# Moved weight splits, two waits removed, and router matmuls spread one tile per unit, in a two-layer attention and mixture-of-experts kernel

### What does this kernel compute?

```python
def attention(h, Wq, Wk, Wv, Wo):          # 8 query heads, 4 key/value heads, width 128, causal
    q, k, v = heads(h @ Wq), heads(h @ Wk), heads(h @ Wv)
    q, k = rotate(q), rotate(k)            # q * cos + rotate_half(q) * sin
    attn = softmax(where(causal, -inf, q @ k.T / sqrt(128)))
    return merge_heads(attn @ v) @ Wo

def mixture(x, scale, gate_w, gate_b, mlp1_w, mlp1_b, mlp2_w, mlp2_b):   # 16 experts, 4 chosen
    t = x * rsqrt(mean(x * x) + 1e-5) * scale
    vals, idx = top_k(t @ gate_w.T + gate_b, 4)
    route = scatter(softmax(vals), idx)
    for e in range(16):
        h = t @ mlp1_w[e].T + mlp1_b[e]
        s = swiglu(h)                      # the linear half is clipped to the constant 7
        acc += route[e] * (s @ mlp2_w[e].T + mlp2_b[e])
    return x + acc

x = x + attention(layernorm(x), ...)
x = x + mixture(layernorm(x), ...)         # its output is the kernel's
```

### What was edited?

In the last head group the splits of the second, third and fourth group of up weights go to later or earlier steps, the wait of GpSimd on `mix_normed` before the fourth split and before its fifth addition to `x` are taken out. In the last mixture the transposes and lowerings of batch 1 move one unit earlier, and the router matmuls go from two tiles in each of units 22 to 25 to one tile in each of units 20 to 27.

```diff
--- before.py
+++ after.py
@@ -1866,12 +1866,11 @@
                         split_gate()
                     if n == ("moments", 0):
                         split_up(0)
-                    if n == ("root", 0):
+                    if n == ("root", 1):
                         split_up(1)
-                    if n == ("root", 1):
+                    if n == ("turn", 0):
                         split_up(2)
                     if n == ("turn", 1):
-                        pool.wait_ge(mix_normed, 2)
                         split_up(3)
                     if what == "project" and n == (0, 0):
                         split_weights_of(g + 2)
@@ -1879,8 +1878,6 @@
                         add_rotation(*n, slot_of(n[1]), rotations(g, *n))
                     if what == "close":
                         b, _, half = BLOCKS[n]
-                        if last and n == NB // B:
-                            pool.wait_ge(mix_normed, 1)
                         xs = t.x[:, b * TB + half * QB:b * TB + half * QB + QB, :]
                         pool.wait_ge(out_taken, from_one(g * NB + (n + 1)))
                         pool.wait_ge(added, from_one(g * NB + n))
@@ -2280,8 +2277,8 @@
         AGGREGATE_AT, VALUE_AT, GUESS_AT, ROOT_AT, SECOND_AT = 4, 5, 6, (7, 8, 9), 10
         ROWS_AT = {11 + i: range(TB + 2 * i, TB + 2 * i + 2) for i in range(TB // 2)}
         TURN_WEIGHT_AT = {3: 0, 5: 1, 36: 2, 38: 3}
-        TURN_AT, LOWER_AT = {15: 2, 19: 3}, {16: 2, 20: 3}
-        GATE_AT = {22 + i: range(TB + 2 * i, TB + 2 * i + 2) for i in range(TB // 2)}
+        TURN_AT, LOWER_AT = {14: 2, 18: 3}, {15: 2, 19: 3}
+        GATE_AT = {20 + i: TB + i for i in range(TB)}
         BIAS_AT, TOP_AT, MARK_AT, ASK_AT, POWERS_AT, WEIGH_AT = 28, 28, {29: 0, 30: 1}, 31, 32, 33
         INPUT_AT = {2 + i: QT + i for i in range(QT)} | {20 + i: TB + i for i in range(TB)}
 
@@ -2495,8 +2492,7 @@
                 if n in TURN_AT:
                     turn_in(TURN_AT[n])
                 if n in GATE_AT:
-                    for tile in GATE_AT[n]:
-                        gate(tile)
+                    gate(GATE_AT[n])
                 if n in TURN_WEIGHT_AT:
                     turn_weight(TURN_WEIGHT_AT[n])
                 down(n)
```

### What did one profiled run look like?

The page is one execution under the profiler, slowest core; times in us unless marked ns, Lnnn a source line. Parts: engine busy times, 40 slices in busy tenths (PEclk is TensorE's granted clock), DMA queues, the critical chain, the costliest instruction groups (busy, mean ns, idle before and its releaser), DMA issues.

```text
span 961.3 us, 17522 instructions
## 1 busy us (share of the span) xinstructions
PE 895.2 (93%) x6208; PEld 582.2 (61%) x6208; DVE 725.9 (76%) x1499; ACT 619.7 (64%) x1251; POOL 360.8 (38%) x401
## 2 busy tenths in 40 slices
PE   2689999999999999998799999999999999999998
PEld 1313222322232223455688989988988899889897
DVE  7789999999999998758655555555465556797877
ACT  3258888888888888644755556465555555365765
POOL 5700000000000010121676769386929694147422
PEclk9779999999999999999799999999999999999999
DMA  2410111111000000000000000000000003000000
GB/s 69 136 56 24 34 54 40 39 35 34 23 18 24 20 1 11 8 1 18 1 1 1 1 17 2 2 1 17 1 1 2 1 1 89 1 1 12 12 12 12
DMA packets 23375, 20.10 MB, mean 21 GB/s; under 512 B 5177, under 2 KB 17441, under 8 KB 23289
## 3 DMA queue, kind: packets, MB, share of 16 engines
q1 hardware_dynamic: 23288, 18.99, 6.7%
HBM read 14.26 MB, written 4.59 MB: 20 GB/s over the span
## 4 chain that ended last, share of the span: by engine, by line
PE 63%; DVE 21%; POOL 7%; issue 4%; ACT 2%; DMA 2%; SPq 0%; DVEq 0%; POOLq 0%; ACTq 0%
DVE halves L831 14%; PE a_sum L2231 9%; PE summed L1045 7%; PE m_down L2487 6%; PE score_bank L1032 5%; PE a_turn L2216 4%; PE max_bank L992 4%; PE max_bank L1005 3%; PE a_scores L1734 3%; PE a_scores L1735 3%; PE a_scores L1736 3%; POOL a_rotated L1828 2%; POOL a_crossed L1826 2%; PE m_hid L2305 2%; PE m_hid L2307 2%
## 5 line engine op out<-in xcount | busy, mean ns | idle before, releaser
L956 ACT ACTIVATE probs<-score_bank 128x512 f32<-128x512 f32 x512 | 267.5, 601 | 74.5 <-PE score_bank L1032 74.3
L831 DVE TENSOR_REDUCE halves<-max_bank 128x2 f32<-128x1024 f32 x256 | 298.5, 1219 | 11.6 <-PE max_bank L992 9.5
L2231 PE MATMUL a_sum<-a_v,a_turned 128*128 128x128 f32 x1152 | 165.4, 281 | 2.4 <-ACT a_turned L2091 1.5
L1761 ACT ACTIVATE a_probs<-a_scores,a_lowest 128x896 f32<-128x896 f32 (+7 forms) x128 | 94.9, 742 | 106.9 <-DVE a_lowest L1756 106.0
L2231 PEld LDWEIGHTS a_sum<-a_v,a_turned 128*128 128x128 f32 x1152 | 145.7, 193 | 3.5 <-ACT a_turned L2091 2.1
L992 PE MATMUL max_bank<-k_stack,q_stack 48*128 48x512 bf16 x512 | 117.9, 398 | 25.2 <-DVE halves L831 24.4
L1045 PE MATMUL summed<-probs,v_tile 128*32 128x512 f32 x1024 | 138.1, 612 | 0.0
L1032 PE MATMUL score_bank<-q_stack,k_stack 50*128 50x512 bf16 x512 | 132.4, 385 | 3.2 <-ACT probs L956 2.2
L1756 DVE TENSOR_REDUCE a_lowest<-a_scores 128x1 f32<-128x896 f32 (+7 forms) x128 | 96.3, 755 | 31.4 <-PE a_scores L1738 30.4
L754 POOL COPY v_tile<-values 128x128 f32<-128x128 f32 x16 | 4.7, 295 | 303.6 <-PE summed L1045 303.4
L992 PEld LDWEIGHTS max_bank<-k_stack,q_stack 48*128 48x128 bf16 x512 | 25.2, 93 | 124.7 <-DVE halves L831 110.5
(11 more groups left out here) (343 smaller groups left out, 1622.9 us busy)
## 6 DMA issues: line engine op xcount, KB each, us to landing
rope<-in_rope SPq DMA_DIRECT2D x8, 256.0 KB, 3.0
rope<-in_L_ffn_mlp_w SPq DMA_DIRECT2D x8, 256.0 KB, 4.8
q_parts<-l_q_parts SPq DMA_DIRECT2D x2, 768.0 KB, 4.8
k_parts<-l_k_parts SPq DMA_DIRECT2D x2, 768.0 KB, 6.4
q_stack<-q_parts SPq DMA_DIRECT2D x30, 48.0 KB
k_stack<-k_parts SPq DMA_DIRECT2D x30, 48.0 KB
x<-in_L_attn_x SPq DMA_DIRECT2D x2, 512.0 KB, 4.2
q_stack<-shift SPq DMA_DIRECT2D x64, 2.0 KB
```

The source lines that it names most:

```text
L831: dve.reduce_max(halves[:, u % 2, half, :].rearrange("p (x t) -> p x t", x=2)[:, :, qt], max_bank[place % RING][:, :, :], AX_X).then_inc(f ...
L956: act.activation(probs[:, step % PROBS, x, :], score_bank[e % SCORES][:, :], ACT.Exp, scale=SCALE0).then_inc(prob_ready, 1)
L1761: act.activation(probs[:, k % 2, c, 0:row_width(n)], row_of(n), ACT.Exp, bias=lowest[:, n % 8:n % 8 + 1], accum_out=weight[:, k % 4, c:c + ...
L2231: last_use = pe.matmul(sum_bank[:, c * P:(c + 1) * P], turned[:, m % SLOTS, i * P:(i + 1) * P], v[:, b, first + i, q, :], start=(first + i ...
```

### What were the times without the change?

| what | value |
|---|---|
| measured time, median of 3 (lowest to highest) | 963.35 us (962.23 to 965.38) |
| the profiled execution's own time | 963.35 us |
| span of its profile | 961.3 us |
| PE busy | 895.2 us (93%) |
| DVE busy | 725.9 us (76%) |
| ACT busy | 619.7 us (64%) |
| POOL busy | 360.8 us (38%) |
| PE busy in 850 to 930 us | 79.97 of 80 us, granted clock 1.00 |
| PE busy in 818 to 850 us | 30.27 of 32 us, granted clock 1.00 |
| DVE attention output L2013, last before the fifth addition of GpSimd in the last group | starts at 819.64 us, takes 0.69 us |
| DVE L425 in the preparation of batch 0 | 820.45 us, takes 0.17 us |
| PE transposes L119 in the preparation of batch 0 | 824.28 and 827.65 us |

### What was predicted before the run?

TensorE was taken to bound the kernel where the change acts (busy 79.97 of 80 us); 963.35 + 3.0 (mixture) + 1.0 (last head group) = 967.35 us, predicted as 967.3 us, range 965.0 to 970.0.

### Did it help?

The kernel now needs 0.73% more time.

The changed kernel takes 970.91 us (median of 6 runs, 969.53 to 972.38) against 963.79 us of the kernel before (median of 6 runs, 962.23 to 965.38): a ratio of 1.0073, 95% interval 1.0056 to 1.0089, or 7.1 us slower. The profiled execution took 971.26 us, its span is 969.1 us.

The account below looks back on a forecast made before the run.

Parts of the forecast that it names:

- the stalls of the mixture: Last mixture: TensorE stalls ahead of batch 1's first transpose and the first router matmuls, 3.0 us lost together.
- the hold of VectorE by GpSimd: Last head group: GpSimd's addition and two splits, back to back, delay VectorE's small operations and rows by 2 to 3 us.
- The mixture, forecast 3.0 us: Last mixture: units 20 and 21 still to do when the lowering ends, 2 x 1.59 - 0.16 = 3.0 us lost.
- The first stall: Last mixture: batch 1's first transpose, asked one unit earlier, still waits for GpSimd's normalised rows; TensorE stalls some 1.6 us.
- Spreading the router matmuls: Last mixture: router tiles spread over eight units remove no matmul and leave their sum as it is.
- The last head group, forecast 1.0 us: Last head group: VectorE delayed 2 to 3 us, about 1 us of it free, some 1 us lost on TensorE.
- about 1 us of slack ahead of the transposes is free: Last head group: about 1 us of VectorE's 2 to 3 us delay costs TensorE nothing.
- The way to the other side: VectorE, relieved of a split, gains about 1 us of idle time from 818 to 850; neither stall appears: 962.3 us.

### Why was the prediction wrong?

The forecast was slower, 967.3 us with a range up to 970.0; measured were 970.91 us against 963.79 us, 7.1 us slower (5.4 to 8.6 us by the ratio's interval). The direction was right, and so were the stalls of the mixture and the hold of VectorE by GpSimd; what the hold costs TensorE was put at less than half of what it is, since its slack was taken at the wrong step, and about 2 us were in no term. Of the 3.56 us by which the median lies above the forecast's sum of 967.35 us, 1.41 are from the last head group, -0.34 from the mixture, 0.44 from the kernel before (963.79 instead of 963.35 us), and 2.05 are in no term.

**The cause.** TensorE is the bound, and the change makes it wait in three new places. In the last head group an addition and two splits of GpSimd run beside VectorE's work in SBUF, the on-chip memory of all engines, and hold it (three operations of VectorE take 2.4 us longer): the change in this part alone takes 968.07 us against 964.7 us, and lengthens the stretch from the first statistics to the first down matmul from 34.70 to 37.13 us. In the last mixture the first transpose of batch 1 is asked for before GpSimd has written its rows, and the first router matmul before VectorE has lowered its input: this part alone takes 967.5 us against 964.7 us, and lengthens the stretch from the first down matmul to the last bias unit from 109.57 to 112.22 us. In the changed kernel the two stretches lose 2.41 and 2.66 us.

**The mixture, forecast 3.0 us, measured 2.66 us: held, with two small errors that partly cancel.** The argument was that asking earlier does not make the rows or the lowering earlier, so that each unit asked too soon is a unit (1.59 us) lost. The traces show it: the first router matmul came 36.19 us after the first down matmul instead of 36.76, so 0.57 us earlier, but with two units less done: 2 x 1.59 - 0.57 = 2.6 us. With the transposes alone moved the stretch lost 1.04 us; with the router matmuls alone moved to directly behind the lowering, 1.36 us. The inputs were taken to come at the same time, and 0.16 us between lowering and matmul to be slack; it was none, as the matmul again started 0.15 us behind the lowering (886.95 + 0.74 = 887.69, then 887.84). The first stall was put at about 1.6 us; the transpose, asked a unit earlier, did start 0.54 us earlier (24.47 instead of 25.01 us after the first down matmul), since the rows were ready earlier, and 1.59 - 0.54 = 1.05 us are left. Of the 0.54 us, 0.42 are there when GpSimd starts the rows (20.35 instead of 20.77 us after the first down matmul): in the kernel before, an addition of GpSimd and an operation of VectorE start within 0.01 us of each other and VectorE's takes 0.73 us, in the changed kernel it takes 0.43. No term of the forecast had this gain, and why that tie falls differently is not shown.

**Spreading the router matmuls, forecast no effect: held.** The argument was that the matmuls and their sum stay the same. A unit with one router tile takes 1.92 us and one with two 2.25 us, against 1.59 us without: 8 x 0.33 = 2.6 us against 4 x 0.66 = 2.6 us.

**The last head group, forecast 1.0 us, measured 2.41 us: the step that failed.** The delay of VectorE was well put, at 2 to 3 us; at its next copy it was 2.37 us (from the first statistics 11.73 instead of 9.36 us). The step that failed was that "about 1 us of slack ahead of the transposes is free". It took TensorE's transposes of the normalised rows for the next thing that needs VectorE, and there is one before them: the copy of the attention's transposed probabilities, which ended at 821.27 + 0.69 = 821.96 us in the kernel before, with the matmul that needs its bank starting at 822.10. There was next to no slack, and the whole delay went to TensorE: that matmul now waited 2.50 us. The slack was there, 0.8 us of it, but behind this copy: the rows ended at 822.21 + 1.11 = 823.32 us and their transposes started at 824.12 us (the timeline has 824.12 and 827.49 us, not the 824.28 and 827.65 of the table of the kernel before). With the wait ahead of the fifth addition alone taken out, one operation of VectorE took 1.27 us instead of 0.17, the matmul waited 1.21 us, and the stretch lost 1.05 us; the two splits that now follow the addition bring the rest. The Trainium skill, on the page "SBUF — State Buffer", section "SBUF: two separate sides", says that VectorE and GpSimd share a port pair, and that of a GpSimd operation and a VectorE operation that needs the pair (one with two inputs in SBUF, if GpSimd's reads SBUF, or one in a two-port mode) the one that starts first locks it for the whole instruction while the other blocks. The trace agrees: the three held operations have two inputs in SBUF and end within 0.03 us of the end of GpSimd's, and a copy out of PSUM beside GpSimd keeps its 0.69 us.

**What was in no term.** The two stretches account for 5.07 us, just short of the interval's lower end of 5.4 us and 2.0 us short of the median. In the profiled executions of the two kernels the rest lies ahead of the changed code: the first statistics start at 814.54 us instead of 811.91. Over the eight kernels profiled that start lies anywhere from 811.91 to 815.38 us, though nothing ahead of it differs in the program, and it does not follow the edits: it was at 812.63 us with the mixture's part alone and at 814.29 us with a single wait taken out. Most of the spread is there by the middle of the span: VectorE's first addition to `x` in the first layer's mixture starts anywhere from 427.81 to 431.33 us, and from there to the first statistics the eight take 383.5 to 384.1 us. So this share looks like a difference between executions, not a cost of the change; whether a part of it is a constant cost of the changed program, for instance from where its code lies, stays open and was not tried. A part may lie in the sample of the kernel before: 31 later executions of it had a median of 964.7 us, 0.9 us above the six of this comparison. With all else as it was, 5.07 us would have put the kernel at 968.9 us, within the range.

**The way to the other side** was that VectorE's statistics would gain about 1 us once a split no longer ran beside them. They did not: the eight of them took 1.77 us in both traces, with a split of GpSimd beside them in both, and both stalls of the mixture appeared.

### What carries over to other kernels?

Where one engine is the bound and a step that it waits for is asked earlier, look at when its input is done: the bound engine then loses the distance between the asking and the input, however early the step stands in the order. A wait that keeps GpSimd still while VectorE works in SBUF can look like a leftover, as GpSimd seems to idle in it for nothing; count the operations of VectorE in that stretch, and the next thing behind them that the bound engine needs. Slack has to be measured to the first consumer behind the delayed engine, in the order of its program, not to the consumer of the step that was moved.

### What was not expected of the hardware?

For their length, short operations suffer most from the neighbour: ones of 0.17 us were held 0.35, 0.95 and 1.10 us, the last beside an operation of GpSimd of 1.27 us, and one of the four row operations (0.33 us at the median) took 1.02 us. Between two holds one operation of VectorE slipped through at its full speed (0.17 us at 824.92, GpSimd's next began at 824.94). When both start within 0.01 us of each other either can be the one that is held: VectorE's took 0.73 us and GpSimd's 0.46 in three of the eight profiled kernels, 0.43 and 0.74 or 0.75 in the five others.

The two marked stretches, in which TensorE runs at its full clock of 2.4 GHz (granted clock 1.00), repeated within 0.15 us wherever two of the eight profiled kernels had the same program in them, while the 812 us ahead of them varied by 3.5 us: an effect of 1 us that the medians of 10 and 18 runs left unclear (ratio 1.0008, interval 0.9989 to 1.0026) could be read from the distance of two marks in one trace. It is not the limit for shorter pieces: from the first down matmul to the first bias unit, five kernels with the same program up to there took 26.24 us (two of them) or 26.48 to 26.49 us (three), by the way the tie fell.
